# A two-layer decoder on one core: four-bit weights decoded by pairs, ScalarE making the pair values and VectorE copying them by predicate

## The chip, the cores and the metric

The kernel runs on one core of one Trainium2 chip. The metric is the time on the device in microseconds (us), the median of the runs. A core has TensorE (PE in the profile; its weight loads are PEld), VectorE (DVE), ScalarE (ACT), GpSimd (POOL) and SyncE (SP), which here issues every DMA. Engines run their own programs and wait for each other on semaphores.

## The reference

Two decoder layers over 2048 tokens (32 sequences of 64) of width 512, all in float32. Each layer is attention with heads of 16, cross-attention to a context, and a feed-forward part, each added to x and followed by a layer norm. The change touches only the feed-forward part of layer 1, whose weights are given as codes of four bits:

```python
NF4_CODE = jnp.array([-1.0, -0.6961928009986877, ..., 0.0, ..., 0.7229568362236023, 1.0])   # 16 values
def dequant_nf4(q, absmax, shape):
    w = NF4_CODE[q.reshape(-1)]
    w = w.reshape(-1, BLOCK) * absmax[:, None]      # BLOCK = 64
    return w.reshape(shape)
Wg = dequant_nf4(gate_q, gate_absmax, (M, HD))      # M = 1792, HD = 512
Wu = dequant_nf4(up_q, up_absmax, (M, HD))
Wd = dequant_nf4(down_q, down_absmax, (HD, M))
g = jnp.einsum('bsh,mh->bsm', x, Wg)
u = jnp.einsum('bsh,mh->bsm', x, Wu)
h = jax.nn.silu(g) * u
return jnp.einsum('bsm,hm->bsh', h, Wd)
```

The codes lie in HBM as int32, one code to a word.

## The kernel before

All steps are written out by hand into one list by a planner (`Plan`), and each engine's program walks that list and waits on semaphores. The stages follow each other: 0 heads of 16, 1 cross-attention 0, 2 feed-forward 0, 3 heads of 16, 4 cross-attention 1, 5 feed-forward 1. The tokens are split into 4 groups of 512. The hidden dimension of the feed-forward part of layer 1 is split into 7 sets of 256 rows (`FSETS`); a set has three matrices of 128 x 1024 in SBUF (gate, up, down), so there are 21 matrices.

**Stage 5** has 28 tasks (7 sets x 4 groups). Step G1 of a task makes the gate product in the `pp` banks (ScalarE takes Silu from them) and the up product in the `sc` banks (VectorE multiplies the two into `OT`); step G2 makes the down product in the two `ou` banks, tile by tile, and VectorE adds each of its four tiles to X. TensorE may start tile i+2 only when VectorE has added tile i. The order is G1(0), G1(1), G2(0), G1(2), G2(1), and so on.

**Stage 4** has 16 tasks (4 sets x 4 groups; numbered 0 to 15 here). Near the end of a task stand B (scores), D with output tiles 0 and 1, B, D with tiles 2 and 3. Then come T (transposes of the probabilities into the `tr` banks, which ScalarE copies to PT), part 0 of the projections of the task after the next, and C (values), which needs the copies in PT. The projected q goes from a `pp` bank to QT by ScalarE or VectorE by turns; VectorE has the first q when the task just finished has an odd number.

**Decoding.** VectorE decodes the 21 matrices ahead of their use, in small pieces between its other work. A matrix is 16 pieces: one cast of the codes to bfloat16 (`dequantise`, k = 0), then for each of the fifteen codes other than zero a compare and a multiply-add into the float32 accumulator (the first code is one instruction). GpSimd multiplies the finished matrix by its scales (L885) and SyncE loads the codes and scales of the next. `place_dequantising` gives the pieces to steps: 2 to the first D of a stage 4 task and 4 to the second until the 48 of set 0 are used; 4 to the last D of the third set, 3 to each D of the last set; and in stage 5, 3 to each G1 (behind the up product of its first half) and 8 to each G2 (one behind each of the first three adds, five behind the last).

The core of it on VectorE, k > 1:

```python
link(dve.tensor_scalar(dq_e, dq_b, float(code), None, ALU.is_equal))
dve.wait_ge(s_dqe, chain[0])
link(dve.scalar_tensor_tensor(out=acc, in0=dq_e, scalar=float(CODE[code]), in1=acc,
                              op0=ALU.mult, op1=ALU.add))
```

Of the kernel before, what the change touches and what calls it, by code (L numbers as in the profile page):

```python
# [57 lines left out]
                 0.44070982933044434, 0.5626170039176941, 0.7229568362236023, 1.0], np.float32)  # L58
FUTURE = -3.0e38
# [11 lines left out]
CODES_USED = [k for k in range(16) if CODE[k] != 0.0]  # L71
# [45 lines left out]
class Plan:  # L117
# [330 lines left out]
    def place_dequantising(self):  # L448

        at = 0
        first = next(s for s in self.steps if s.kind == "G1")
        freed = max(i for i, s in enumerate(self.steps)
                    if s.kind == "D" and s.task.kind == CROSS1 and s.task.wset == self.last_cross - 1)
        per_set = 3 * (len(CODES_USED) + 1)
        for i, s in enumerate(self.steps):
            limit = per_set if i < freed else 2 * per_set if i < self.steps.index(first) else FSETS * per_set
            count = 0
            if s.kind == "D" and s.task.kind == CROSS1 and not (s.task.last_group and s.tiles[0]):  # L460
                count = 3 if s.task.last_set else 2 if s.tiles[0] == 0 else 4
            elif s.kind == "G1":
                count = 3
            elif s.kind == "G2":
                count = 8
            end = min(at + count, limit)
            s.pieces = (at, end)
            at = end
        assert at == FSETS * per_set


def decoder_kernel(nc, x_tok, x_T, ctx_T, pos, mask, hd_w, cross0_w, c1T, c2T, w1T, w2t, cross1_w,
# [8 lines left out]
    with ExitStack() as ctx:  # L481
# [25 lines left out]
        small = sb("small", [P, 152])  # L507
# [10 lines left out]
        masked = part(1)  # L518
        mx, sums, rinv = part(4, 8), part(4, 8), part(4, 8)
# [18 lines left out]
        PTf = PT[:, :, :].rearrange("p a n -> p (a n)")  # L538
        Ef = E[:, :, :].rearrange("p a n -> p (a n)")
# [19 lines left out]
        dq_e = VBf[:, 512:1024].bitcast(BF16)  # L559
# [100 lines left out]
        s_dqe = sem("dq_equal")  # L660
        s_dqa = sem("dq_added")
# [50 lines left out]

        per_matrix = len(CODES_USED) + 1

        @block.sync
        def _(sp):
# [137 lines left out]
        def _(pool):  # L854
# [3 lines left out]
            pool.wait_ge(s_init, 3)  # L858
# [88 lines left out]
        def _(act):  # L947
# [31 lines left out]
            act.wait_ge(s_init, 3)  # L979
            late = None  # L980
            for st in steps:
# [131 lines left out]
                if st.kind == "G1":  # L1113
# [3 lines left out]
                    for c, u in enumerate(st.gate):  # L1117
                        act.wait_ge(full["pp"], u.n + 1)
                        act.activation(silu[:, task.n % 2, c, :], bank("pp", u)[:, :],  # L1119
                                       ACT.Silu).then_inc(by_act["pp"], 1)  # L1120

        @block.vector
        def _(dve):
# [14 lines left out]
            dve.wait_ge(s_init, 3)  # L1138
            dve.tensor_copy(causal_b[:, :], causal[:, :]).then_inc(s_cb, 1)
            dve.tensor_copy(ident_h[:, :], ident[:, :]).then_inc(s_cb, 1)  # L1140
            chain = [0]

            def dequantise(p):

                m, k = divmod(p, per_matrix)
                s, which = divmod(m, 3)
                acc = dq[s % 3][:, 1024 * which:1024 * which + 1024]

                def link(ins):
                    chain[0] += 1  # L1150
                    ins.then_inc(s_dqe, 1)

                if chain[0]:
                    dve.wait_ge(s_dqe, chain[0])
                if k == 0:
                    dve.wait_ge(s_dqq, 16 * (m + 1))
                    dve.tensor_copy(dq_b, dq_q).then_inc(s_dqb, 1)
                    return
                code = CODES_USED[k - 1]
                if k == 1:  # L1160
                    dve.wait_ge(s_dqb, m + 1)

                    if s >= 3:
                        if which < 2:
                            g1 = gate_tasks[GROUPS * (s - 2) - 1].g1
                            dve.wait_ge(full["pp"], g1.gate[1].n + 1)
                            dve.wait_ge(full["sc"], g1.up[1].n + 1)
                        else:
                            dve.wait_ge(full["ou"], gate_tasks[GROUPS * (s - 2) - 1].g2.ou[-1].n + 1)
                    elif s:  # L1170
                        dve.wait_ge(full["ou"], plan.set_done[n_sets - 3 + s])
                    link(dve.tensor_scalar(acc, dq_b, float(code), float(CODE[code]), ALU.is_equal, ALU.mult))
                    return
                link(dve.tensor_scalar(dq_e, dq_b, float(code), None, ALU.is_equal))  # L1174
                dve.wait_ge(s_dqe, chain[0])
# [596 lines left out]
```

## Time and profile before

| | |
|---|---|
| median of 3 runs | 3742.63 us (3741.68 to 3743.12) |
| the profiled execution, its own time | 3741.92 us |
| its span, first to last instruction | 3740.1 us |
| mean granted TensorE clock | 0.995 |
| busy: PE, PEld, DVE, ACT, POOL | 97%, 58%, 57%, 26%, 27% |
| stage 5, from its first product to its last | 3119.61 to 3726.5 us |

The shares of the busy row are means over stages with different limits. In the groups of rows further down, a row of the timeline gives the start, the duration, the engine, the line, output <- input, the shape and, in square brackets, the idle time before it with what ended it. Matmul durations overlap, so what a matmul costs in a run of many is read from the distance between starts.

### The profile page before, as it was taken

Reading aid. Unit: us, or ns where it says so; the run is one execution under the profiler, and the core shown is the slowest. Engines: PE = TensorE matmul, PEld = TensorE weight load, DVE = VectorE, ACT = ScalarE, POOL = GpSimd, SP = SyncE. Lnnn points to the kernel's source line nnn. Section 1 sums busy time; section 2 is a strip of 40 time slices with the busy share of each in tenths; the row PEclk is TensorE's granted clock in tenths of the full one; section 3 lists DMA queues with packets and bytes.
Section 4 is the critical chain, followed back from the end, with each engine's and each line's share of the span. In section 5 each row is a group of like instructions: output and inputs, shape, how many; then the busy total and the mean of one; then the engine's idle time right before and its main releaser. Section 6 shows DMA issues by size and latency. Waiting matters only on the chain. (4 is left out here: it accounts for less than half of the span.)

```text
span 3740.1 us, 40798 instructions
## 1 busy us (share of the span) xinstructions
PE 3619.9 (97%) x15261; PEld 2155.8 (58%) x15288; DVE 2145.9 (57%) x3441; ACT 955.5 (26%) x1950; POOL 992.5 (27%) x877
## 2 busy tenths in 40 slices
PE   7999999999999999999999899999999999999998
PEld 5665667667667667654444566565666654444443
DVE  5775444444444444544444667655453457999995
ACT  3443222222222222221011255333222222000000
POOL 4554443444344343400000355311110110000000
PEclk9999999999999999999999999999999999999999
DMA  4001000000000000100000100011000000111111
GB/s 179 29 1 40 1 29 1 29 1 29 29 1 29 1 29 1 34 15 12 23 12 18 43 12 1 7 44 33 12 27 1 6 6 17 34 34 34 34 29 45
DMA packets 83583, 89.88 MB, mean 24 GB/s; under 512 B 28320, under 2 KB 59424, under 8 KB 82752
## 3 DMA queue, kind: packets, MB, share of 16 engines
q1 hardware_dynamic: 83392, 87.28, 7.6%
q8 instruction: 126, 2.06, 0.2%
q14 instruction: 65, 0.53, 0.0%
HBM read 83.07 MB, written 4.19 MB: 23 GB/s over the span
## 5 line engine op out<-in xcount | busy, mean ns | idle before, releaser
L1439 PE MATMUL pp<-HT,W 128*128 128x512 f32 (+2 forms) x3904 | 1329.3, 493 | 40.0 <-DMA HT<-x_T 13.9
L1439 PEld LDWEIGHTS pp<-HT,W 128*128 128x128 f32 (+1 forms) x3904 | 629.4, 190 | 626.2 <-issue 606.1
L922 POOL TENSOR_TENSOR E<-E,small 128x512 f32<-128x512 f32 x256 | 264.8, 1056 | 1100.6 <-DVE small L1190 1100.6
L1439 PE MATMUL ou<-W,OT 128*128 128x512 f32 x896 | 405.3, 596 | 9.9 <-DVE X L1348 9.2
L1348 DVE TENSOR_TENSOR X<-X,ou 128x512 f32<-128x512 f32 x320 | 217.1, 683 | 179.8 <-PE ou L1439 179.6
L894 POOL TENSOR_TENSOR SW<-SW,AUX 128x512 f32<-128x512 f32 x160 | 210.4, 1315 | 405.4 <-ACT SW L971 405.3
L970 ACT ACTIVATE SW<-pp 64x512 f32<-64x512 f32 x224 | 123.0, 549 | 727.6 <-PE pp L1439 720.4
L1439 PEld LDWEIGHTS ou<-W,OT 128*128 128x128 f32 x896 | 163.0, 190 | 205.3 <-issue 169.9
L1439 PEld LDWEIGHTS pp<-W,HT 128*128 128x128 f32 x2304 | 267.3, 192 | 17.5 <-issue 15.3
L1439 PE MATMUL pp<-W,HT 128*128 128x128 f32 (+1 forms) x2304 | 269.9, 275 | 0.2 <-DVE QT L1239 0.2
L976 ACT ACTIVATE E<-E 128x512 f32<-128x512 f32 x256 | 156.0, 627 | 408.9 <-DVE E L1290 407.8
L1239 DVE TENSOR_TENSOR QT<-pp,AUX 128x512 f32<-128x512 f32 x128 | 88.2, 689 | 292.8 <-ACT SW L971 292.8
L1288 DVE TENSOR_REDUCE small<-sc 128x8 f32<-128x512 f32 (+1 forms) x256 | 175.9, 687 | 70.9 <-PE sc L1519 36.1
L1176 DVE SCALAR_TENSOR_TENSOR W<-VB,W 128x1024 f32<-128x1024 bf16 x168 | 205.9, 1225 | 5.8
L1439 PE MATMUL ou<-W,PT 128*128 128x512 f32 x448 | 198.7, 596 | 2.6 <-DVE X L1348 1.5
L1187 DVE TENSOR_REDUCE small<-E 128x8 f32<-128x512 f32 (+1 forms) x256 | 169.5, 662 | 24.6 <-ACT E L976 24.6
L1290 DVE TENSOR_TENSOR E<-sc,small 128x512 f32<-128x512 f32 x256 | 177.1, 692 | 8.8
L1332 DVE TENSOR_TENSOR X<-X,ou 128x512 f32<-128x512 f32 x160 | 108.6, 679 | 124.8 <-PE ou L1585 124.8
L942 POOL TENSOR_SCALAR small<-small 128x4 f32<-128x4 f32 x24 | 5.9, 246 | 653.3 <-DVE small L1368 653.3
L1053 ACT ACTIVATE PT<-tr 128x512 f32<-128x512 f32 x256 | 139.2, 594 | 142.1 <-PE tr L1530 141.2
L1119 ACT ACTIVATE PT<-pp 128x512 f32<-128x512 f32 x56 | 33.4, 597 | 538.6 <-PE pp L1439 538.6
L898 POOL TENSOR_TENSOR QT<-QT,SW 128x512 f32<-128x512 f32 x128 | 162.1, 1266 | 11.4 <-DVE QT L1239 1.5
(129 smaller groups left out, 4685.7 us busy)
## 6 DMA issues: line engine op xcount, KB each, us to landing
W<-cross_q SPq DMA_DIRECT2D x8, 1024.0 KB, 5.6
W<-cross_o SPq DMA_DIRECT2D x8, 1024.0 KB, 8.6
HT<-x_T SPq DMA_DIRECT2D x4, 1024.0 KB, 11.8
X<-x_tok SPq DMA_DIRECT2D x4, 1024.0 KB, 15.6
HT<-ctx_T SPq DMA_DIRECT2D x4, 1024.0 KB, 15.9
HT<-ctx_T SPq DMA_DIRECT2D x16, 256.0 KB, 4.9
out<-X SPq DMA_DIRECT2D x4, 1024.0 KB, 4.3
W<-w1T SPq DMA_DIRECT2D x7, 512.0 KB, 4.0
```

What stands on the lines that cost most here:

```text
L894: pool.tensor_tensor(sw3, sw3, sinv, ALU.mult).then_inc(s_swsin, 1)
L898: pool.tensor_tensor(dst, dst, sw3, ALU.add).then_inc(s_rope, 1)
L922: pool.tensor_tensor(e3, e3, rinv[:, n % 4, 0:blocks].unsqueeze(2).to_broadcast([P, blocks, 512 // blocks]), ALU.mult).then_inc(s_prob, 1)
L970: act.activation(SW[0:64, r % 2, 0:n], bank("pp", u)[64:P, 0:n], ACT.Copy)
L976: act.activation(E[:, n % 4, :], E[:, n % 4, :], ACT.Exp, scale=SCALE[unit.task.kind]).then_inc(s_exp, 1)
L1053: act.activation(dst, src, ACT.Copy).then_inc(by_act["tr"], 1)
L1176: link(dve.scalar_tensor_tensor(out=acc, in0=dq_e, scalar=float(CODE[code]), in1=acc, op0=ALU.mult, op1=ALU.add))
L1187: dve.tensor_reduce(sums[:, n % 4, 0:blocks], blocked(E[:, n % 4, :], blocks), AX.X, ALU.add).then_inc(s_sum, 1)
L1288: dve.tensor_reduce(mx[:, n % 4, 0:blocks], blocked(ps[:, :], blocks), AX.X, ALU.max).then_inc(s_max, 1)
L1290: dve.tensor_tensor(blocked(e, blocks), blocked(ps[:, :], blocks), mx[:, n % 4, 0:blocks].unsqueeze(2).to_broadcast([P, blocks, 512 // blo ...
L1348: dve.tensor_tensor(X[:, tile, :], X[:, tile, :], bank("ou", u)[:, :], ALU.add).then_inc(by_dve["ou"], 1)
L1439: ins = pe.matmul(ps, lhsT, rhs, start=i == 0, stop=i == len(pairs) - 1)
```

## The change

A code is written as 2k + b. The value of pair k is CODE[2k] + b * STEP[k], with STEP[k] the difference within the pair. ScalarE makes these values for all 1024 columns, with the lowest bit b of each code as input: pair 0 goes straight into the accumulator, pairs 1 to 7 into one of three buffers in SUM, an array that stages 0 to 3 have finished with. VectorE makes a mask (code >= 2k) and copies pair k into the accumulator where the mask is set, k from 1 to 7. So a matrix is 8 pieces: ScalarE has one instruction in each; VectorE has none for k = 0 and two for each other k. After pair 7 VectorE fetches the next matrix: one bitwise AND of the codes' low halves with 1 (a 16-bit view with step 2) and the cast to bfloat16. GpSimd's multiply by the scales stays; at the start GpSimd sets eight more columns of `small`, which all three engines wait for with the older ones. Seven picks per matrix stand where fifteen codes stood; the pieces are placed anew: 1 or 2 to a D, 2 to a G1, 4 to a G2.

```diff
+PAIRS = 8
...
-        per_set = 3 * (len(CODES_USED) + 1)
+        per_set = 3 * PAIRS
...
-                count = 3 if s.task.last_set else 2 if s.tiles[0] == 0 else 4
+                count = 2 if s.task.last_set or s.tiles[0] else 1
             elif s.kind == "G1":
-                count = 3
+                count = 2
             elif s.kind == "G2":
-                count = 8
+                count = 4
...
+        dq_mask = VBf[:, 512:1024].bitcast(U16)
+        dq_odd = SUMf[:, 3072:3584].bitcast(U16)
+        dq_pair = SUMf[:, 0:3072].rearrange("p (r n) -> p r n", r=3)
...
+            for k in range(PAIRS):
+                pool.memset(even_code[:, k:k + 1], float(CODE[2 * k])).then_inc(s_init, 1)
...
-                        pool.wait_ge(s_dqe, (m + 1) * (2 * len(CODES_USED) - 1))
+                        pool.wait_ge(s_pick, (m + 1) * (PAIRS - 1))
...
+            def pair_values(p):
+
+                m, k = divmod(p, per_matrix)
+                s, which = divmod(m, 3)
+                if k == 0:
+                    act.wait_ge(s_odd, m + 1)
+                    if s >= 3:
+                        if which < 2:
+                            g1 = gate_tasks[GROUPS * (s - 2) - 1].g1
+                            act.wait_ge(full["pp"], g1.gate[1].n + 1)
+                            act.wait_ge(full["sc"], g1.up[1].n + 1)
+                        else:
+                            act.wait_ge(full["ou"], gate_tasks[GROUPS * (s - 2) - 1].g2.ou[-1].n + 1)
+                    elif s:
+                        act.wait_ge(full["ou"], plan.set_done[n_sets - 3 + s])
+                    dst = accumulator(m)
+                else:
+                    n = m * (PAIRS - 1) + k - 1
+                    if n >= 3:
+                        act.wait_ge(s_pick, n - 2)
+                    dst = dq_pair[:, n % 3, :]
+                act.activation(dst, dq_odd, ACT.Identity, bias=even_code[:, k:k + 1],
+                               scale=float(STEP[k])).then_inc(s_pair, 1)
...
+                        if c == 0:
+                            for p in range(*st.pieces):
+                                pair_values(p)
+                elif st.kind in ("D", "G2"):
+                    for p in range(*st.pieces):
+                        pair_values(p)
...
+            def fetch_codes(m):
+
+                dve.wait_ge(s_dqq, 16 * (m + 1))
+                if m:
+                    dve.wait_ge(s_pair, m * PAIRS)
+                dve.tensor_scalar(dq_odd, dq_q.bitcast(U16)[:, ::2], 1, None, ALU.bitwise_and).then_inc(s_odd, 1)
+                dve.tensor_copy(dq_b, dq_q).then_inc(s_dqb, 1)
...
-                link(dve.tensor_scalar(dq_e, dq_b, float(code), None, ALU.is_equal))
-                dve.wait_ge(s_dqe, chain[0])
-                link(dve.scalar_tensor_tensor(out=acc, in0=dq_e, scalar=float(CODE[code]), in1=acc,
-                                              op0=ALU.mult, op1=ALU.add))
+                dve.tensor_scalar(dq_mask, dq_b, 2.0 * k, None, ALU.is_ge).then_inc(s_dqe, 1)
+                dve.wait_ge(s_dqe, n + 1)
+                dve.wait_ge(s_pair, m * PAIRS + k + 1)
+                dve.copy_predicated(accumulator(m), dq_mask, dq_pair[:, n % 3, :]).then_inc(s_pick, 1)
+                if k == PAIRS - 1 and m + 1 < 3 * FSETS:
+                    fetch_codes(m + 1)
```

The order of instructions moves at three places that the prediction speaks of.

VectorE in stage 5, before, from behind an up product (L1413 is the multiply of Silu and up, L1348 an add to X, VB holds the compared codes):

```order
L1174 TENSOR_SCALAR VB<-VB 128x1024
L1176 SCALAR_TENSOR_TENSOR W<-VB,W 128x1024
L1174 TENSOR_SCALAR VB<-VB 128x1024
L1176 SCALAR_TENSOR_TENSOR W<-VB,W 128x1024
L1174 TENSOR_SCALAR VB<-VB 128x1024
L1176 SCALAR_TENSOR_TENSOR W<-VB,W 128x1024
L1413 TENSOR_TENSOR OT<-sc,PT 128x512
L1348 TENSOR_TENSOR X<-X,ou 128x512
L1174 TENSOR_SCALAR VB<-VB 128x1024
L1176 SCALAR_TENSOR_TENSOR W<-VB,W 128x1024
L1348 TENSOR_TENSOR X<-X,ou 128x512
```

The same engine and stage after the change, a stretch with the end of a matrix in it (L1457 and L1392 are the multiply and the add, SUM<-SW is the AND):

```order
L1216 TENSOR_SCALAR VB<-VB 128x1024
L1219 COPY_PREDICATED W<-VB,SUM 128x1024
L1201 TENSOR_SCALAR SUM<-SW 128x1024
L1202 CAST VB<-SW 128x1024
L1457 TENSOR_TENSOR OT<-sc,PT 128x512
L1216 TENSOR_SCALAR VB<-VB 128x1024
L1219 COPY_PREDICATED W<-VB,SUM 128x1024
L1457 TENSOR_TENSOR OT<-sc,PT 128x512
L1392 TENSOR_TENSOR X<-X,ou 128x512
L1216 TENSOR_SCALAR VB<-VB 128x1024
L1219 COPY_PREDICATED W<-VB,SUM 128x1024
L1392 TENSOR_TENSOR X<-X,ou 128x512
```

A G1 now carries at most two pairs of decoding instructions in place of three, and a G2 four in place of eight; the AND and the cast of the next matrix follow straight upon the last pick.

ScalarE in stage 4, before, around the end of a task (E<-E is the exponential, PT<-tr the copy of the transposed probabilities, OT<-ou the values):

```order
L1011 ACTIVATE VR<-pp 128x384
L976 ACTIVATE E<-E 128x512 x4
L1053 ACTIVATE PT<-tr 128x512 x2
L1013 ACTIVATE QT<-pp 96x8x64
L1014 ACTIVATE QT<-pp 32x8x64
```

The same place after the change, task 2, where a new matrix begins in the second D:

```order
L1059 ACTIVATE VR<-pp 128x384
L1000 ACTIVATE E<-E 128x512 x2
L1024 ACTIVATE SUM<-SUM,small 128x1024
L1000 ACTIVATE E<-E 128x512 x2
L1024 ACTIVATE SUM<-SUM,small 128x1024
L1024 ACTIVATE AUX<-SUM,small 128x1024
L1101 ACTIVATE PT<-tr 128x512 x2
```

Pair values (L1024) now stand between the two exponentials and, two of them, between the second one and the copies to PT.

ScalarE in stage 5, where Silu (PT<-pp) stood alone, 56 in a row, after the change:

```order
L1167 ACTIVATE PT<-pp 128x512
L1024 ACTIVATE SUM<-SUM,small 128x1024 x2
L1167 ACTIVATE PT<-pp 128x512
L1024 ACTIVATE SUM<-SUM,small 128x1024 x2
L1024 ACTIVATE W<-SUM,small 128x1024
L1024 ACTIVATE SUM<-SUM,small 128x1024
L1167 ACTIVATE PT<-pp 128x512
```

Six pair values have moved in for each task, two between the two Silus and four behind them.

## Rows read from the trace of the kernel before

**Rows 1.** The page: busy time, and the 40 slices of VectorE and TensorE's clock.

```profile
PE 3619.9 (97%) x15261; PEld 2155.8 (58%) x15288; DVE 2145.9 (57%) x3441; ACT 955.5 (26%) x1950; POOL 992.5 (27%) x877
...
DVE  5775444444444444544444667655453457999995
...
PEclk9999999999999999999999999999999999999999
```

**Rows 2.** Busy time by stretch (us and instructions, PE, PEld, DVE, ACT, POOL, clock).

```profile
3200.00:3300.00 100.00, 98.35 (x227) 42.31 (x226) 97.43 (x124) 5.97 (x10) 8.06 (x3) 1.00 0.11 32
```

**Rows 3.** Who TensorE waited for, 2440 to 3740 us (total, times, longest).

```profile
PE ou L1439 <- DVE X L1348: 12.8, 34, 0.7
PE pp L1439 <- DVE QT L1247: 6.8, 3, 4.3
```

**Rows 4.** Timeline of TensorE in stage 5: the starts of some G1, two G2 tiles.

```profile
3119.61 3.60 PE L1439 MATMUL pp<-HT,AUX 128*128 128x512 f32 x8
...
3201.59 3.60 PE L1439 MATMUL pp<-HT,W 128*128 128x512 f32 x8
...
3305.12 1.98 PE L1439 MATMUL ou<-W,OT 128*128 128x512 f32 x4 [0.55 <-DVE X L1348]
...
3656.63 3.60 PE L1439 MATMUL pp<-HT,AUX 128*128 128x512 f32 x8
...
3677.23 3.60 PE L1439 MATMUL pp<-HT,AUX 128*128 128x512 f32 x8
```

**Rows 5.** Timeline of TensorE in stage 4: its waits for VectorE; clock from 3057 us.

```profile
2616.16 3.67 PE L1439 MATMUL pp<-HT,W 128*96 128x512 f32 x8 [1.28 <-DVE QT L1247]
...
3047.69 1.94 PE L1564 MATMUL ou<-PT,VR 128*96 128x256 f32 x8 [0.78 <-DVE X L1348]
...
3057.32 6.66 PE L1439 MATMUL pp<-HT,W 128*96 128x512 f32 x8 [4.26 <-DVE QT L1247]
...
3057.00:3060.00 3.00, 2.68 (x4) 0.97 (x5) 0.27 (x1) 0.00 (x0) 0.39 (x1) 0.50 0.64 175
```

**Rows 6.** Timeline, 3313 to 3319 us: the end of one matrix, the next begins.

```profile
3313.28 0.69 DVE L1157 CAST VB<-SW 128x1024 bf16<-128x1024 int32 x1
3313.33 2.85 POOL L885 TENSOR_TENSOR AUX<-AUX 128x1024 f32<-128x1024 f32 x1 [29.11 <-DVE AUX L1176]
...
3314.07 2.66 DVE L1172 TENSOR_SCALAR AUX<-VB 128x1024 f32<-128x1024 bf16 x1
...
3316.76 0.43 DVE L1174 TENSOR_SCALAR VB<-VB 128x1024 bf16<-128x1024 bf16 x1
...
3318.48 0.43 DVE L1174 TENSOR_SCALAR VB<-VB 128x1024 bf16<-128x1024 bf16 x1
```

**Rows 7.** VectorE's groups by shape, 2700 to 3740 us (busy, mean ns).

```profile
L1176 DVE SCALAR_TENSOR_TENSOR W<-VB,W 128x1024 f32<-128x1024 bf16 x168 | 205.9, 1225 | 5.8
...
L1174 DVE TENSOR_SCALAR VB<-VB 128x1024 bf16<-128x1024 bf16 x264 | 112.3, 425 | 5.1
L1348 DVE TENSOR_TENSOR X<-X,ou 128x512 f32<-128x512 f32 x152 | 102.6, 680 | 34.9 <-PE ou L1439 34.9
L1413 DVE TENSOR_TENSOR OT<-sc,PT 128x512 f32<-128x512 f32 x56 | 38.4, 685 | 36.7 <-PE sc L1439 36.7
```

**Rows 8.** Groups by shape in other stages, nearest to the new instructions.

```profile
L1285 DVE COPY_PREDICATED sc<-KR,small 128x512 f32<-128x512 uint16 x58 | 40.3, 695 | 124.4 <-PE sc L1512 124.4
...
L1221 DVE TENSOR_SCALAR KR<-PT 128x2048 uint16<-128x2048 int32 x1 | 1.2, 1227 | 7.2 <-DMA PT<-mask 7.2
...
L976 ACT ACTIVATE E<-E 128x512 f32<-128x512 f32 x256 | 156.0, 627 | 408.9 <-DVE E L1290 407.8
...
L1086 ACT ACTIVATE OT<-ou 128x256 f32<-128x256 f32 x64 | 24.5, 383 | 57.1 <-PE ou L1557 56.2
L1011 ACT ACTIVATE VR<-pp 128x512 f32<-128x512 f32 x32 | 19.2, 599 | 75.7 <-PE pp L1439 75.7
```

**Rows 9.** Timeline of ScalarE and TensorE at the end of task 2 of stage 4.

```profile
2561.81 0.63 ACT L976 ACTIVATE E<-E 128x512 f32<-128x512 f32 x1 [0.69 <-DVE E L1290]
...
2561.86 1.04 PE L1530 MATMUL tr<-ident,E 128*128 128x128 f32 x8
...
2562.55 1.08 ACT L1053 ACTIVATE PT<-tr 128x512 f32<-128x512 f32 x2
...
2566.17 1.89 PE L1564 MATMUL ou<-PT,VR 128*96 128x256 f32 x8
```

More of the change, by code:

```diff
@@ L58, with exact_step @@
                  0.44070982933044434, 0.5626170039176941, 0.7229568362236023, 1.0], np.float32)
+def exact_step(low, high):
+    step = np.float32(np.float64(high) - np.float64(low))
+    for near in (step, np.nextafter(step, np.float32(9)), np.nextafter(step, np.float32(-9))):
+        if np.float32(low + near) == high:
+            return near
+    raise ValueError("no step leads from one code to the next")
+STEP = [exact_step(CODE[2 * k], CODE[2 * k + 1]) for k in range(8)]
 FUTURE = -3.0e38
@@ L70 @@
 STAGES = [(0, HD16, 1), (1, CROSS0, 8), (2, "ffn0", FSETS), (3, HD16, 1), (4, CROSS1, 4), (5, "ffn1", FSETS)]
-CODES_USED = [k for k in range(16) if CODE[k] != 0.0]
+PAIRS = 8
 class Use:
@@ L518, in decoder_kernel @@
         masked = part(1)
+        even_code = part(PAIRS)
         mx, sums, rinv = part(4, 8), part(4, 8), part(4, 8)
@@ L659, in decoder_kernel @@
         s_dqb = sem("dq_codes_converted")
-        s_dqe = sem("dq_equal")
-        s_dqa = sem("dq_added")
+        s_odd = sem("dq_odd_codes_ready")
+        s_dqe = sem("dq_mask_ready")
+        s_pair = sem("dq_pair_values_ready")
+        s_pick = sem("dq_pair_picked")
         s_dqd = sem("dq_matrix_done")
@@ L709, in values_free, with accumulator @@
                     eng.wait_ge(full["ou"], old.units[-1].ou[-1].n + 1)
-        per_matrix = len(CODES_USED) + 1
+        per_matrix = PAIRS
+        def accumulator(m):
+            s, which = divmod(m, 3)
+            return dq[s % 3][:, 1024 * which:1024 * which + 1024]
         @block.sync
@@ L750, in load_codes @@
                 if m:
+                    sp.wait_ge(s_odd, m)
                     sp.wait_ge(s_dqb, m)
@@ L879, in _ @@
                     if k == per_matrix - 1:
-                        s, which = divmod(m, 3)
-                        acc = dq[s % 3][:, 1024 * which:1024 * which + 1024]
-                        pool.wait_ge(s_dqe, (m + 1) * (2 * len(CODES_USED) - 1))
+                        acc = accumulator(m)
+                        pool.wait_ge(s_pick, (m + 1) * (PAIRS - 1))
                         pool.wait_ge(s_dqs, 32 * (m + 1))
@@ L977, in exponential @@
                                scale=SCALE[unit.task.kind]).then_inc(s_exp, 1)
-            act.wait_ge(s_init, 3)
+            def pair_values(p):
+                m, k = divmod(p, per_matrix)
+                s, which = divmod(m, 3)
+                if k == 0:
[17 more added lines that the diff above has]
+                               scale=float(STEP[k])).then_inc(s_pair, 1)
+            act.wait_ge(s_init, 3 + PAIRS)
             late = None
@@ L1143, in dequantise @@
             def dequantise(p):
                 m, k = divmod(p, per_matrix)
[L1146 to L1153, printed above, removed]
-                    dve.wait_ge(s_dqe, chain[0])
                 if k == 0:
-                    dve.wait_ge(s_dqq, 16 * (m + 1))
-                    dve.tensor_copy(dq_b, dq_q).then_inc(s_dqb, 1)
+                    if m == 0:
+                        fetch_codes(0)
@@ L1158, in dequantise @@
                     return
-                code = CODES_USED[k - 1]
+                n = m * (PAIRS - 1) + k - 1
+                if n:
+                    dve.wait_ge(s_pick, n)
                 if k == 1:
                     dve.wait_ge(s_dqb, m + 1)
[L1163 to L1173, printed above, removed]
```

10 lines of the change are left out of this document (4 added, 6 removed).

## The prediction

> **What bounds the kernel now.** I read the page first. TensorE is busy 97% of the span at a granted clock of nine tenths or more in all 40 slices, VectorE 57% on average [rows 1]. In the average nothing waits for VectorE. But the slices of VectorE go to 9 in five of the last six, which are stage 5, and the stretch from 3200 to 3300 us has VectorE busy for 97.43 us of 100, ScalarE for 5.97 [rows 2]. The view of waits says who pays: from 2440 us on TensorE waited 12.8 us for the adds to X, in 34 waits none over 0.7 us, and 6.8 us for copies to QT, in three [rows 3]. So in stages 4 and 5 TensorE is the bound, with VectorE so close behind that it holds TensorE up now and then. Before stage 4 the change does nothing.
>
> The waits in that view are short of the whole loss, since TensorE's durations hide some of it. The distance between starts shows it. A task that waits for nothing takes 3677.23 - 3656.63 = 20.60 us (48 matmuls, 0.43 us each). From the G1 at 3201.59 to the one at 3677.23 are 22 tasks in 475.64 us, 21.62 each [rows 4]; free of waits they would take 453.2. **22.4 us** is all that VectorE costs in stage 5, and the most that any relief can give there. From 3119.61 to 3201.59 and behind 3677.23 nothing of the kind is lost. The wait in the middle of a G2, 0.55 us [rows 4], is its usual form: tile 2 waits for the add of tile 0, which stands behind decoding.
>
> In stage 4 TensorE waited for VectorE four times: 1.28 us twice (a second one at 2791.25 like the one shown), 0.78 and 4.26, 7.6 us in sum. Behind the last the granted clock is 0.50, TensorE's lower level, and eight matmuls take 6.66 us instead of about 3.6, 3.0 more [rows 5].
>
> **Why VectorE is at its limit.** Decoding pieces start 1.72 us apart (3318.48 - 3316.76) [rows 6]: a compare of 0.43 and a multiply-add of 1.23 us [rows 7], and a gap. A matrix is 14 such, 24.1 us, and a cast and a first code, 0.69 and about 2.0 us (0.69 alone, 2.66 when GpSimd's multiply by the scales is under way [rows 6]). That is 26.8 us; a task of stage 5 has 11 of 16 pieces, 18.4 us, and 3.7 us of multiplies and adds (two and four, 0.61 to 0.68 each [rows 7]). 22.1 us against TensorE's 20.60: VectorE falls behind until TensorE waits for it.
>
> **The change, part by part.**
>
> The compare becomes a mask with a 2-byte output, same shape, same rate: 0.43 us. A 2-byte integer output runs fast elsewhere (2048 columns from int32 in 1.227 us, two a cycle [rows 8]); at that rate it would be 0.69. The multiply-add becomes a predicated copy. The trace has one, of 512 columns in PSUM, at 695 ns [rows 8], as long as any two-input operation of that size, so one column a cycle; I take the multiply-add's 1.23 us for 1024 columns in SBUF, which the shape and two SBUF inputs make its nearest row. Bounds: 0.69 at two a cycle, 2.3 at one in two cycles. So a piece still costs 1.72 us, with bounds of 1.2 and 2.8, and the gain is in the count: 7 for 14.
>
> At a matrix's end VectorE makes the AND (0.69 at two columns a cycle, 1.23 at one; I take 0.7) and the cast, which now lies where the first code lay and waits for GpSimd's multiply: 2.5 us. A matrix costs 12.0 + 3.2 = 15.2 us. A task has 6 of 8 pieces, 11.4 us, plus 3.7: **15.1 us against 20.60**. VectorE has 5 us to spare per task. Within a G2 the third gap closes: the add of tile 0 ends about 2.4 us into G2, its piece at 4.1, the add of tile 1 at 4.8, and tile 3 needs that at 5.15 (three tiles of 1.72). No matrix ends in the piece behind tile 0: with 40 pieces done ahead of stage 5 and six a task, ends fall behind tile 1 or 3 of a G2, or at the end of a G1. The stage's 22.4 us go entirely. With 128 pieces left at six a task decoding ends some 21 tasks in, about two ahead of before, and each set is whole several tasks before its first G1.
>
> ScalarE makes 168 pair values. From 256 to 512 columns its copies grow from 383 to 599 ns, 0.84 ns a column, so a value of 1024 from SBUF is 627 + 512 * 0.84 = 1057 ns [rows 8]. In stage 5 that is 6.3 us a task on an engine that has 1.2 now. The three buffers let it run ahead of the picks, and a Silu late by a few us hurts nobody: the first is wanted by VectorE 3.43 us later. The Trainium skill, "ScalarE: Activation LUTs", section "What ACT_TABLE_LOAD costs", gives an ACTIVATE with a [128,1] bias as about 280 ns + 0.833 ns a column, 1133 ns by that estimate. By it the stage 4 delay below would be 0.15 us larger at each place, under 1 us in all.
>
> The same skill, "ScalarE: Activation LUTs", section "Rules for kernel authors", speaks against handing additions and multiplications to ScalarE and wants them on VectorE. By it the values would stay on VectorE and the queue effects of stage 4 below would go; the sum with it would be 1 to 4 us lower than mine.
>
> **Stage 4** is where the new instructions can be in somebody's way. GpSimd's products and SyncE's loads keep their order there; ScalarE's queue is strict. Two values of the second D now stand ahead of the copies to PT, on which TensorE's next C waits. At the end of task 2 TensorE's D ends where T starts, at 2561.86, the second exponential ends at 2562.44, the copies take 1.08 and C starts at 2566.17 [rows 9]: 2.6 us to spare for two values of 2.1. So most tasks lose nothing. The exceptions, each an estimate from the same rows' durations:
> - Task 2: pair 0 of a new matrix stands there and waits for the AND, thus for VectorE's last add (about 2562.8, 0.7 behind D with its latency), pick (1.72, to 2564.5) and AND (2565.2). Value to 2566.3, copies to 2567.4: +1.2 us.
> - Task 5: a matrix ends in its first D; AND and blocked cast delay the exponentials by about 1.6 us: +1.0.
> - Task 7: two pieces and AND and cast in the second D, in place of four pieces: its 1.28 stays, +0.2.
> - Task 3: four pieces become two: its 1.28 goes.
> - Task 13: the first D has a matrix's end, the second one piece in place of three; ScalarE's copies to PT come about 3.9 us late where TensorE lost 5.04 (0.78 + 4.26): -1.1. If the clock then holds, another -3.0; I count half, -1.5.
> - Task 14: transposes for layer norm follow T directly and need a bank that ScalarE empties behind its two values: +2.1.
>
> Sum +0.6; call it +1 less what VectorE's shorter first D gives back: **0, between -8 and +6**. The eight settings at the start (the older two took 0.10 us each) lie under the loads, before GpSimd's first use of them at 22 us: nothing.
>
> **Sum.** -22.4 + 0 on a profiled execution of 3741.92 us (span 3740.1) gives 3719.5. That execution is 0.7 us under the median of 3742.63; from the median, 3720.2. Forecast **3720 us**.
>
> **Rivals.**
> 1. The predicated copy in SBUF is slow (one column in two cycles, 2.3 us; a piece of 2.8). For: the only row of it is PSUM with a one-value source. Against: that row is at full rate. VectorE would need 6/8 * (7 * 2.8 + 3.2) + 3.7 = 20.8 us a task, its old tie with TensorE. The add of tile 1 then ends 0.7 us after tile 3 needs it, in most of 21 tasks, and VectorE lags as before: 15 us of the 22.4 return, 3735. The point is a piece of 2.07 us (5.15 - 2.4 - 0.68).
> 2. Slower: ScalarE's queue in stage 4. A value from 2-byte integers with a bias column is in no row. Two of them fit in the 2.6 us of [rows 9] up to 1.3 us each. Beyond, each of the 12 tasks with two values in the second D loses 2 * (d - 1.3). The 22.4 us of stage 5 are eaten at d = 2.2, and at d = 2.6 the time is 3742.6 - 22.4 + 31 = 3751. For: an engine that is 26% busy [rows 1] is no cover where the queue is strict. Against: its per-column rate is the same in all rows shown, and 2.6 would be 2.5 times that.
> 3. The other side of the stage 4 list: VectorE is relieved there more than ScalarE's queue costs, the 7.6 us and the clock's 3.0 all return: 3742.6 - 22.4 - 10.6 = 3710.
> 4. No pair of the decoding was the cause of the waits (it does not do what it says). The add that tile 2 waits for stands behind decoding in the timeline, and tasks behind the last piece have no wait, so I give it next to nothing: 3742.
>
> **How the numbers follow.** My forecast 0.75, rival 1 0.08, rival 2 0.04, rival 3 0.10, rival 4 and others 0.03. The forecast's own spread is 3714 to 3727. To hold 8 in 10 the range takes in rival 3 and reaches two thirds of the way to rival 1: 3710 to 3730. What a measurement of this kernel tells from no change is 0.2%, 7.5 us: 3735 to 3750. Rival 1 ends at that edge, so half of it counts as the same. Faster 0.90, same 0.06, slower 0.04.
>
> **What would show it.** Right: G1 starts of stage 5 20.6 us apart throughout, no wait for the adds to X but the last; VectorE at about 73% in 3200 to 3300, pieces 1.72 us apart; COPY_PREDICATED at 1.23, ScalarE's values at 1.06, 168 of them, ScalarE near 36% there; new waits of TensorE for ScalarE's copies to PT at tasks 2, 5, 13 and 14, 1 to 4 us each, none elsewhere. Wrong: a COPY_PREDICATED of over 1.6 us, periods above 21 us, waits for PT in most tasks of stage 4, or VectorE idle in front of its picks with ScalarE as the releaser, which my account of the three buffers rules out.

## The result, and the profile after

| | before | after |
|---|---|---|
| median of 4 runs, side by side | 3742.77 us (3741.68 to 3743.12) | 3722.45 us (3721.61 to 3723.65) |
| ratio | | 0.9948, 95% [0.9936, 0.9961] |
| span of the profiled execution | 3740.1 us | 3719.8 us |
| stage 4: the transposes near 2440 us to the first G1 (2440.58 to 3119.61; 2441.22 to 3121.74) | 679.03 us | 680.52 us |
| stage 5: first up product to the last (3123.04 to 3708.17; 3125.17 to 3687.86) | 585.13 us | 562.69 us |

The kernel became 20.3 us faster; the interval of the ratio lies wholly below 1. The last two rows are the bookkeeping for everything below. Two starts of TensorE are subtracted, so they also count what TensorE loses inside a run of matmuls. Stage 5 gave back 22.44 us, stage 4 took 1.49; the rest of the span differs by 0.64 ahead of stage 4.

The page after the change; it answers to [rows 1]:

```profile
PE 3610.7 (97%) x15261; PEld 2160.1 (58%) x15288; DVE 1932.5 (52%) x3147; ACT 1132.0 (30%) x2118; POOL 995.0 (27%) x885
...
DVE  5774444444444444554444667544443356677743
```

Of VectorE's last six slices the first five read 6, 7, 7, 7 and 4 where they were 9. The same stretch as in [rows 2], and two short stretches of stage 4 (us and instructions of PE, PEld, DVE, ACT, POOL, then the clock):

```profile
3200.00:3300.00 100.00, 100.00 (x235) 44.23 (x234) 70.70 (x86) 35.57 (x38) 8.13 (x3) 1.00 0.14 39
3051.00:3055.00 4.00, 3.85 (x9) 2.76 (x10) 4.00 (x10) 1.47 (x6) 0.26 (x2) 0.50 0.00 0
...
3098.00:3101.00 3.00, 3.00 (x15) 2.63 (x16) 2.93 (x4) 1.67 (x4) 0.00 (x0) 0.50 0.00 0
```

TensorE is busy without a gap in the first; VectorE has 29 us of 100 to spare. Who TensorE waited for from 2440 us on, as in [rows 3]:

```profile
PE ou L1608 <- ACT PT L1101: 6.7, 4, 4.0
PE tr L1643 <- ACT PT L1101: 4.1, 2, 3.6
...
PE ou L1483 <- DVE X L1392: 0.7, 1, 0.7
```

The 34 waits for adds to X have become one, and those for QT are gone. In their place stand waits for ScalarE's copies to PT. Where they are, in the timeline of TensorE in stage 4:

```profile
2568.26 1.97 PE L1608 MATMUL ou<-PT,VR 128*96 128x256 f32 x8 [1.11 <-ACT PT L1101]
...
2699.57 1.97 PE L1608 MATMUL ou<-PT,VR 128*96 128x256 f32 x8 [0.90 <-ACT PT L1101]
...
3051.15 3.73 PE L1608 MATMUL ou<-PT,VR 128*96 128x256 f32 x8 [3.98 <-ACT PT L1101]
...
3054.67 7.99 PE L1483 MATMUL pp<-HT,W 128*128 128x512 f32 x16
...
3097.83 3.53 PE L1643 MATMUL tr<-ident,X 128*128 128x128 f32 x16 [3.57 <-ACT PT L1101]
```

These are tasks 2, 5, 13 and 14. Behind the two long waits the clock is 0.50, the lower level: eight matmuls of C take 3.73 us in place of 1.89, and sixteen products 7.99 in place of 7.03.

Two things make the copies to PT late. ScalarE at the end of task 13, whose transposes start at 3042.70 us:

```profile
3046.10 0.63 ACT L1000 ACTIVATE E<-E 128x512 f32<-128x512 f32 x1 [10.93 <-DVE E L1334]
...
3047.42 0.63 ACT L1000 ACTIVATE E<-E 128x512 f32<-128x512 f32 x1 [0.69 <-DVE E L1334]
3047.96 1.13 ACT L1024 ACTIVATE W<-SUM,small 128x1024 f32<-128x1024 uint16 x1
...
3049.00 1.13 ACT L1024 ACTIVATE SUM<-SUM,small 128x1024 f32<-128x1024 uint16 x1
```

The two values hold the copies back by 2.08 us, until 3050.04. But the second exponential also starts 4.72 us behind the transposes, where before the change it was 2.96 (3045.40 - 3042.44): ScalarE waits for VectorE, which first makes the AND and a cast that GpSimd's multiply blocks (the rows stand in the last section). In the tasks 2 and 5 VectorE has a part in it too, as the prediction said.

The new instructions by group (busy, mean ns), 2700 to 3740 us:

```profile
L1024 ACT ACTIVATE SUM<-SUM,small 128x1024 f32<-128x1024 uint16 x132 | 144.1, 1137 | 43.2 <-DVE W L1219 27.5 <-DVE AUX L1219 15.7
L1219 DVE COPY_PREDICATED W<-VB,SUM 128x1024 f32<-128x1024 uint16 x84 | 109.9, 1308 | 4.2 <-ACT SUM L1024 1.3
...
L1216 DVE TENSOR_SCALAR VB<-VB 128x1024 uint16<-128x1024 bf16 x132 | 56.0, 424 | 0.8
L1202 DVE CAST VB<-SW 128x1024 bf16<-128x1024 int32 x18 | 51.3, 2852 | 0.0
```

The predicated copy takes 1.308 us, the mask 0.424, a pair value 1.137, the blocked cast 2.85.

### The profile page after: what moved, and what is told of

Read it like the earlier page. It is cut to its first block, busy times and chain, and to the rows that moved or that the text cites. A ratio compares the mean times of both kernels' runs of the same rounds, so it can differ in the third digit from the quotient of the medians.

```text
span 3719.8 us, 40857 instructions
## 1 busy us (share of the span) xinstructions
PE 3610.7 (97%) x15261; PEld 2160.1 (58%) x15288; DVE 1932.5 (52%) x3147; ACT 1132.0 (30%) x2118; POOL 995.0 (27%) x885
## 4 chain that ended last, share of the span: by engine, by line
PE 91%; DVE 4%; ACT 2%; issue 1%; POOL 1%; DMA 0%; SPq 0%; POOLq 0%; DVEq 0%; ACTq 0%; another core or an unknown queue 0%
PE pp L1483 42%; PE ou L1483 17%; PE ou L1629 10%; PE sc L1483 5%; PE sc L1548 3%; PE sc L1556 3%; PE tr L1574 3%; PE ou L1591 2%; PE ou L1608 2%; PE sc L1563 1%; PE ou L1601 1%; PE sc L1672 1%; PE tr L1643 1%; PE sc L1550 1%; DVE X L1419 1%
## 5 line engine op out<-in xcount | busy, mean ns | idle before, releaser
L1483 PE MATMUL ou<-W,OT 128*128 128x512 f32 x896 | 397.8, 593 | 0.6 <-ACT OT L1134 0.6
L1392 DVE TENSOR_TENSOR X<-X,ou 128x512 f32<-128x512 f32 x320 | 216.8, 683 | 218.6 <-PE ou L1483 218.1
L1024 ACT ACTIVATE SUM<-SUM,small 128x1024 f32<-128x1024 uint16 x147 | 160.8, 1137 | 43.2 <-DVE W L1219 27.5
L1134 ACT ACTIVATE OT<-ou 128x512 f32<-128x512 f32 (+2 forms) x256 | 125.1, 515 | 80.0 <-PE ou L1601 56.2
## 6 DMA issues: line engine op xcount, KB each, us to landing
X<-x_tok SPq DMA_DIRECT2D x4, 1024.0 KB, 14.7
```

Of the source, the lines that this page charges most:

```text
L1024: act.activation(dst, dq_odd, ACT.Identity, bias=even_code[:, k:k + 1], scale=float(STEP[k])).then_inc(s_pair, 1)
L1392: dve.tensor_tensor(X[:, tile, :], X[:, tile, :], bank("ou", u)[:, :], ALU.add).then_inc(by_dve["ou"], 1)
L1483: ins = pe.matmul(ps, lhsT, rhs, start=i == 0, stop=i == len(pairs) - 1)
```

## The experiments

Ten more kernels ran. Each was timed beside the kernel before on its own chip (its medians there: 3742.20, 3741.54 and 3742.05 us), so the ratios are the safe comparison. The stage columns are distances between two starts of each profiled execution, read as above; stage 4 starts at the same transposes in all of them.

| kernel | median us | ratio to before, 95% | stage 4 | stage 5 |
|---|---|---|---|---|
| before | 3742.77 | | 679.03 | 585.13 |
| changed | 3722.45 | 0.9948 [0.9936, 0.9961] | 680.52 | 562.69 |
| half_codes | 3709.92 | 0.9909 [0.9894, 0.9924] | 669.89 | 562.69 |
| pick_twice | 3775.70 | 1.0092 [1.0074, 1.0109] | 702.84 | 597.49 |
| mask_twice | 3735.02 | 0.9977 [0.9967, 0.9988] | 686.48 | 568.94 |
| value_twice | 3742.51 | 0.9997 [0.9988, 1.0007] | 701.58 | 562.69 |
| values_on_vector | 3726.81 | 0.9961 [0.9948, 0.9975] | 677.32 | 571.22 |
| values_behind | 3721.81 | 0.9950 [0.9937, 0.9962] | 680.86 | 562.69 |
| spread | 3708.43 | 0.9910 [0.9894, 0.9925] | 666.65 | 562.68 |
| spread_behind | 3709.48 | 0.9915 [0.9902, 0.9929] | 667.32 | 562.69 |
| spread_mask_twice | 3715.26 | 0.9928 [0.9911, 0.9944] | 666.66 | 569.66 |
| spread_mask_late | 3708.15 | 0.9908 [0.9893, 0.9922] | 666.66 | 562.73 |

The theory under test: stage 5's gain is VectorE's relief and nothing else, and stage 4 comes out even because the relief there is spent again on ScalarE's strict queue. The main rival: the new instructions themselves, the predicated copy above all, decide the time.

**half_codes: only VectorE's relief.** The kernel before, with seven of the fifteen codes; the other eight are left out, so its weights are not the reference's:

```diff
-CODES_USED = [k for k in range(16) if CODE[k] != 0.0]
+CODES_USED = [k for k in range(16) if CODE[k] != 0.0][:7]
```

with 1 or 2 pieces in a D, 2 in a G1 and 4 in a G2, as in the change.

> The kernel before with only seven of the fifteen codes decoded on VectorE (the other eight are left out, so the weights are not the reference's) and with the piece counts of the changed kernel: VectorE's relief without any value on ScalarE. Theory: stage 5 loses its 22.4 us of waits as in the changed kernel, and stage 4 is free of both VectorE's old waits and of the new ones for ScalarE's copies: 3742.8 - 22.4 - 10 = 3710 us. Rival (ScalarE's values cost nothing, what is left in stage 4 is its own): 3720 to 3724 us.

Measured 3709.92. Relief without ScalarE's work gives 22.44 us in stage 5, to the hundredth what the change gave there, and 9.1 in stage 4, where the change gave nothing. Rival 3 of the prediction (3710) is thus the time of this kernel. Against it the change lost 10.6 us in stage 4. These are not ScalarE's values alone: half_codes also has no AND and no blocked cast ahead of the exponentials of task 13.

**value_twice: the strict queue.** Each pair value is computed twice, the second time over the first:

```diff
+                act.activation(dst, dq_odd, ACT.Identity, ...).then_inc(s_again, 1)
+                act.wait_ge(s_again, p + 1)
                 act.activation(dst, dq_odd, ACT.Identity, ...).then_inc(s_pair, 1)
```

> The changed kernel with each of ScalarE's pair values made twice (same output). A value now takes 2.3 us. Theory: in stage 4 ScalarE's queue is strict, two values fit between the second exponential and the copies to PT up to 1.3 us each, beyond that each of 12 tasks loses 2 * (2.3 - 1.3) = 2 us: 3722 + 24 = 3746 us, a few us more if the clock falls; stage 5 unchanged at 20.60 us a task. Rival (ScalarE is 30 to 36% busy, so its room covers it): 3722 to 3726 us.

Measured 3742.51, and the whole of the loss is in stage 4 (+21.1 us); stage 5 is unmoved, though ScalarE is busy there for 68.20 us of 100 where it was 35.57 (3200 to 3300 us). ScalarE at the end of task 13:

```profile
3063.93 1.13 ACT L1025 ACTIVATE W<-SUM,small 128x1024 f32<-128x1024 uint16 x1
3065.10 1.15 ACT L1028 ACTIVATE W<-SUM,small 128x1024 f32<-128x1024 uint16 x1
3066.15 1.13 ACT L1025 ACTIVATE SUM<-SUM,small 128x1024 f32<-128x1024 uint16 x1
3067.32 1.15 ACT L1028 ACTIVATE SUM<-SUM,small 128x1024 f32<-128x1024 uint16 x1
3068.38 1.07 ACT L1105 ACTIVATE PT<-tr 128x512 f32<-128x512 f32 x2
```

Four values stand ahead of the copies to PT, and TensorE:

```profile
3069.49 3.72 PE L1612 MATMUL ou<-PT,VR 128*96 128x256 f32 x8 [6.35 <-ACT PT L1105]
```

The wait was 3.98 us in the changed kernel; two more values add 2.4. The loss is uneven. Twelve tasks have two pieces in the second D; TensorE loses time at eight of them (0, 1, 2, 5 and 11 to 14), next to nothing at 3, 4, 6 and 7. An engine busy for 35% of the span gave away all that VectorE had won.

**values_on_vector: the same values on the other engine.** VectorE makes each value with one multiply and add ahead of its mask, and ScalarE has nothing of it:

```diff
-                act.activation(dst, dq_odd, ACT.Identity, bias=even_code[:, k:k + 1], scale=float(STEP[k])).then_inc(s_pair, 1)
...
+                dve.tensor_scalar(dq_pair[:, n % 3, :], dq_odd, float(STEP[k]), float(CODE[2 * k]), ALU.mult, ALU.add).then_inc(s_pair, 1)
```

> The changed kernel with the pair values made on VectorE too (one operation with multiply and add each, same output), nothing on ScalarE: what the rule to keep such work on VectorE would have. A value takes 0.72 us, a piece 2.5, a task 0.75 * (8 * 0.72 + 7 * 1.8 + 3.5) + 3.7 = 20.1 us. Theory: VectorE is just under 20.60, but tile 3 of G2 waits 0.4 us for the add of tile 1 in most of 21 tasks, 8 us lost in stage 5; in stage 4 ScalarE's waits go, about 8 us: 3722 us, between 3716 and 3730. Rival (20.1 us is under 20.60, so stage 5 loses nothing): 3714 us.

Measured 3726.81. The value costs 0.69 us on VectorE against 1.14 on ScalarE, but VectorE is the engine with the deadlines. What TensorE waited for, 2440 us on:

```profile
PE ou L1466 <- DVE X L1375: 4.9, 17, 0.7
PE ou L1591 <- DVE X L1375: 3.8, 1, 3.8
PE tr L1626 <- ACT PT L1077: 3.0, 2, 2.7
```

Stage 4 is 3.2 us shorter than in the change, since the waits for PT go down but one for VectorE's add of 3.8 and one for QT of 1.5 come. Stage 5 is 8.5 longer: in sixteen of its tasks a G2 lasts 7.40 us to the next step where it lasted 6.87. The cheaper instruction on the fuller engine is 5 us slower by the spans (3724.8 against 3719.8), and each of its four runs is slower than each of the changed kernel's. It shows one more thing: with no value on ScalarE at all, stage 4 is still 10.7 us longer than in spread below, so ScalarE's queue is not the only cause there.

**pick_twice and mask_twice: a piece made longer.** In the first each predicated copy runs twice, in the second each mask:

```diff
+                dve.tensor_scalar(dq_mask, dq_b, 2.0 * k, None, ALU.is_ge).then_inc(s_again, 1)
+                dve.wait_ge(s_again, n + 1)
                 dve.tensor_scalar(dq_mask, dq_b, 2.0 * k, None, ALU.is_ge).then_inc(s_dqe, 1)
```

> The changed kernel with each predicated copy made twice (the second writes the same values again, so the output is the same). Theory: stage 5 gained because VectorE's time per task fell below TensorE's 20.60 us. A piece now takes 0.43 + 2 * 1.31 and gaps, 3.1 us; a task 0.75 * (7 * 3.1 + 3.5) + 3.7 = 22.6 us, so VectorE is over TensorE again: periods of 22 to 22.6 us in some 20 tasks, 30 to 40 us back in stage 5 and some 5 in stage 4: 3755 to 3765 us. Rival (the gain came from fewer and better placed pieces, not from VectorE's time): pieces and places are those of the changed kernel, 3722 to 3725 us.

> The changed kernel with each mask made twice (same output). A piece takes 2.2 us, a task 18 us, under 20.60. Theory with the two banks of the down product: the add of tile 1 ends 2.4 + 2.2 + 0.7 = 5.3 us into G2 and tile 3 needs it at 5.15, so 0.1 to 0.3 us is lost in most of 21 tasks, and 1 us in stage 4: 3724 to 3728 us, with waits for the adds to X in the middle of G2. Rival (only the mean per task counts): 3722 to 3723 us and no such waits.

Both cost more than expected. pick_twice (3775.70) overloads VectorE in stage 5: in the changed kernel VectorE has 70.70 us of work in 100, 14.6 in a task of 20.60; 5.25 more copies of 1.31 make that 21.5, before the gaps between them. Its G2 are also longer by at least 1.26 us in 21 tasks, most of it in the way found further down; this run does not part the two. From 3500 to 3600 us:

```profile
3500.00:3600.00 100.00, 92.21 (x213) 39.87 (x212) 97.23 (x105) 34.53 (x36) 10.21 (x4) 1.00 0.15 42
```

mask_twice is the surprise. VectorE is busy for 83.36 us of 100 there, which leaves room, and the view of waits shows 0.9 us for the adds to X, yet stage 5 is 6.25 us longer. Where that hides, the last two kernels show. Stage 4 is 6.0 us longer too, where 1 was expected: the waits for PT grow from 10.8 us to 14.7 and one for QT of 1.05 comes, though ScalarE's work is the same, so here it is VectorE that is late.

**spread: fewer pieces at the end of a stage 4 task.** One piece in every D of the first three sets, none in the last set:

```diff
-                count = 2 if s.task.last_set or s.tiles[0] else 1
+                count = 0 if s.task.last_set else 1
```

> The changed kernel with another placing of the pieces alone: one to each D of the first three sets of stage 4, none to the last set (2 or 1 and 2 before), so that stage 5 starts with 24 pieces done, not 40, and at most one pair value stands ahead of the copies to PT. Theory: the waits for ScalarE's copies at tasks 2, 5, 13 and 14 (1.1 + 0.9 + 4.0 + 2.4 us over what was there) and the low clock behind the third (2.8) go, about 11 us: 3711 us; stage 5 stays at 20.60 us a task, since six pieces a task keep each set ahead of its use. Rival (decoding moved into stage 5 crowds it, or the waits come from something else): 3720 us or more.

Measured **3708.43**, the best of all together with one further down: 14 us faster than the change, 0.991 [0.9894, 0.9925] of before. Stage 4 falls to 666.65. Against it the kernel before lost 12.4 us there and the changed one 13.9. Rows account for 13.4 of the 13.9: 10.8 us of waits for PT less the 1.3 that spread keeps, 2.8 for the low clock behind 3051 us (3.73 - 1.89 and 7.99 - 7.03) and 1.05 behind 3097, where the sixteen transposes and the step to C take 3.37 us and took 2.32 before. Stage 5 begins with 24 pieces done in place of 40 and still loses nothing. In TensorE's timeline the place of the 3.98 us reads:

```profile
3043.20 3.60 PE L1483 MATMUL pp<-HT,W 128*128 128x512 f32 x8
3046.64 1.89 PE L1608 MATMUL ou<-PT,VR 128*96 128x256 f32 x8
3048.36 7.03 PE L1483 MATMUL pp<-HT,W 128*128 128x512 f32 x16
```

No wait, and no fall of the clock. But spread takes sixteen of 40 pieces out of stage 4, and with them VectorE's picks as well as ScalarE's values. It shows what the placing cost, not which engine's part of a piece did it.

**values_behind and spread_behind: move the values, not their number.** The values of a second D are issued behind the copies to PT instead of ahead of them, in the changed kernel and in spread:

```diff
                         act.activation(dst, src, ACT.Copy).then_inc(by_act["tr"], 1)
+                    for p in range(*behind_copies):
+                        pair_values(p)
...
+                elif st.kind == "D" and st.task.kind == CROSS1 and st.tiles[0]:
+                    behind_copies = st.pieces
```

> The changed kernel with one move in ScalarE's queue alone: the pair values of the second D of a stage 4 task are made behind the next copies to PT, not ahead of them. Theory: strict order is what costs; copies come 2.2 us sooner, the waits at tasks 2, 5 and 14 go, the one at task 13 falls from 4.0 to about 1.8 and the clock holds: 9 us less, 3713 us. Rival (VectorE then waits for the later values in its picks and brings q to QT late, a wait of the old kind): 3718 to 3725 us with VectorE idle before its picks.

> Both the other placing of the pieces and the values behind the copies to PT. Theory: with one piece to a D no wait is left for the move to take away, so it adds nothing to the other placing: 3711 us, within 2 us of it. Rival (a single value ahead of the copies still costs): 2 to 4 us less than the placing alone.

values_behind missed: 3721.81, no gain; stage 4 is 0.3 us longer. Three of its places in TensorE's timeline:

```profile
2519.62 1.14 PE L1649 MATMUL tr<-ident,X 128*128 128x128 f32 x8 [1.90 <-ACT HT L1149]
2521.50 6.67 PE L1489 MATMUL pp<-HT,W 128*128 128x512 f32 x8 [0.73 <-issue]
...
2794.77 3.67 PE L1489 MATMUL pp<-HT,W 128*96 128x512 f32 x8 [1.10 <-DVE QT L1297]
...
3052.99 3.50 PE L1614 MATMUL ou<-PT,VR 128*96 128x256 f32 x8 [2.56 <-DVE X L1398]
```

The waits changed their names. Two values now stand ahead of the copies to HT, the next thing that TensorE wants from ScalarE, and eight matmuls behind that wait run at the lower clock (6.67 us in place of 3.60). At 3052.99 the copies to PT are early enough, but C now waits for VectorE's add, late by the same AND and blocked cast: that part of the 3.98 us was never ScalarE's. In spread, where each D has one value at most, the move changes nothing: 3709.48.

**spread_mask_twice and spread_mask_late: load or place.** Stage 4 of spread has none of the waits that came with the change, so a loss in stage 5 stands alone. Both have every mask twice; the second has no piece behind tile 0 of a G2:

```diff
-                        if st.kind == "G2":
-                            pieces(st, i, i + 1 if i < 3 else 8)
+                        if st.kind == "G2" and i:
+                            pieces(st, i - 1, i if i < 3 else 8)
```

> The version with one piece in each D of stage 4 (3708.4 us), with each mask written twice. A piece of VectorE is then 2.2 us (0.45, 0.45 and 1.31), over the point of 2.07 us that rival 1 of the prediction named: behind tile 0 of a G2 it makes the add of tile 1 later than tile 3 needs it, by about 0.4 us in each task that has such a piece, three tasks of four. Place theory: with 24 tasks that carry pieces, 18 times 0.39 = 7 us in stage 5, nothing in stage 4, whose D have one piece: 3715 to 3717. Rival, the loss of the doubled mask lay in stage 4 and its view: 3709.

> The same kernel with the doubled masks, but in each G2 no piece behind tile 0: one behind tile 1, one behind tile 2, two behind tile 3. VectorE's work in a task is the same to the instruction. Place theory: no add that TensorE waits for stands behind a piece any more within its own G2, the distance between tasks is 20.60 us again, 3709, within 2 us. Rival, load: VectorE's sum in a task decides, and the time is that of the kernel above, 3715 to 3717.

3715.26 against 3708.15 with the same instructions: place, not load. One G2 of spread_mask_twice (VectorE's two adds, TensorE, and its weight loads):

```profile
3204.42 7.42 PE L1486 MATMUL ou<-AUX,OT 128*128 128x512 f32 x16
...
3206.41 0.69 DVE L1395 TENSOR_TENSOR X<-X,ou 128x512 f32<-128x512 f32 x1 [1.09 <-PE ou L1486]
...
3209.13 0.67 DVE L1395 TENSOR_TENSOR X<-X,ou 128x512 f32<-128x512 f32 x1
...
3209.85 0.30 PEld L1486 LDWEIGHTS ou<-AUX,OT 128*128 128x128 f32 x2 [0.95 <-DVE X L1395]
```

And of spread_mask_late:

```profile
3202.56 7.03 PE L1486 MATMUL ou<-AUX,OT 128*128 128x512 f32 x16
...
3204.55 0.69 DVE L1395 TENSOR_TENSOR X<-X,ou 128x512 f32<-128x512 f32 x1 [1.09 <-PE ou L1486]
3206.20 0.69 DVE L1395 TENSOR_TENSOR X<-X,ou 128x512 f32<-128x512 f32 x1 [0.96 <-PE ou L1486]
```

The add of tile 1 starts 2.72 us behind that of tile 0 in the first and 1.65 in the second. TensorE's sixteen matmuls take 7.42 us instead of 7.03 without an idle gap in the row: the lost 0.39 us sits in the row's duration, and the wait shows at the weight load, not at the matmul. Eighteen tasks of 0.39 are 7.0 us, the measured 6.98; in mask_twice sixteen are 6.25.

The changed kernel was close to this. Its G2 that begins at 3258.65:

```profile
3260.64 0.69 DVE L1392 TENSOR_TENSOR X<-X,ou 128x512 f32<-128x512 f32 x1 [1.09 <-PE ou L1483]
...
3262.90 0.68 DVE L1392 TENSOR_TENSOR X<-X,ou 128x512 f32<-128x512 f32 x1
...
3263.63 0.36 PEld L1483 LDWEIGHTS ou<-W,OT 128*128 128x128 f32 x2 [0.49 <-DVE X L1392]
```

The distance of the adds is 2.26 us, and the weight load already waits. A distance longer by 0.46 lost 0.39, so by this estimate 0.07 us were left. Two other kernels give the same: in values_on_vector the adds start 2.86 us apart and a G2 is 0.53 longer, in pick_twice 3.60 apart and 1.26 longer, which leaves 0.07 and 0.08.

## Why the prediction was right, and where its steps missed

**Stage 5, -22.4 us: as predicted**, to 0.04 us. The measure by starts of G1 [rows 4] gave the size, the view of waits [rows 3] would have given little more than half. In the changed kernel the G1s from 3203.71 us on start 20.60 us apart, and half_codes shows the same 562.69 us without ScalarE's part.

**The piece of 1.72 us.** The mask is 0.42 as said. The copy takes 1.308 us, not the 1.23 of [rows 7]: 6% over its nearest row, inside the bounds. Two pieces in a row start 1.79 us apart (3037.85 and 3039.64). In a G2, where an add follows, the piece takes 1.65. That mis-sizing cost no time.

**Rival 1's point was mis-sized.** The prediction let the piece grow to 2.07 us before tile 3 would be late, 0.35 over its 1.72. The doubled masks put the point at about 1.72 in a G2 (1.65 and the 0.07 left). Two terms were off. The add of tile 1 ends 4.93 us into the G2 (3262.90 + 0.68 - 3258.65) and has 0.07 left, so TensorE needs it at about 5.0 and not at 5.15, since the weight load of tile 3 stands between the add and the product. And the add of tile 0 ends 2.68 us into the G2, not 2.4 (3260.64 + 0.69 - 3258.65). So the forecast of stage 5 stood on 0.07 us of slack where it spoke of a third of a microsecond; that it came out to 0.04 us was in part luck. With a copy 0.1 us longer than it is, 0.03 would have been lost in each of sixteen tasks. No run has rival 1's copy of 2.3 us. Its 15 us agree with an estimate from the slack: 0.92 us in each of sixteen tasks.

**A pair value: 1.137 us, not 1.057.** The trace's own groups, extended by column [rows 8], were 0.08 short. The Trainium skill, "ScalarE: Activation LUTs", section "What ACT_TABLE_LOAD costs", gives 1133 ns by estimate for this form, and the trace agrees with it within 4 ns.

**The rule to keep add and multiply on VectorE missed here.** The prediction put the sum by it 1 to 4 us lower. values_on_vector came out 5 us higher by its span. It credited the queue effects of stage 4 and set nothing against them in stage 5, where the values lengthen the piece behind tile 0: VectorE has 5 us to spare in a task but 0.07 us within a G2. The Trainium skill, "ScalarE: Activation LUTs", section "Rules for kernel authors", argues from the time of one element, and on that the trace agrees (0.69 against 1.14 us for 1024 columns); the two kernels differ by whose queue has a deadline.

**Stage 4, 0 predicted, +1.5 measured**, place by place:

| task | predicted | in the trace |
|---|---|---|
| 2 | +1.2 | 1.11 |
| 3 | 1.28 goes | gone |
| 5 | +1.0 | 0.90 |
| 7 | 1.28 stays, +0.2 | gone |
| 13 | copies to PT 3.9 late; half of the clock's 3.0 comes back | 3.98; clock 0.50, 2.8 lost |
| 14 | +2.1 | 3.57 - 1.16 = +2.4, and 1.05 for the clock |

Missed: task 7, where TensorE no longer waits (the doubled masks bring 1.05 us back at 2794.62, so little was to spare); the clock of task 13, which fell behind a wait of 3.98 as it had behind one of 4.26 [rows 5], so counting half of it back had no ground in the rows; and the fall at task 14. Gains and losses nearly cancel: the zero came out in sum by terms that were partly wrong, and that is luck.

Rival 3's time, 3710, was not this kernel's: spread reached it with one piece to a D, while values_on_vector, with the values off ScalarE's queue, did not. Rival 2 was right that the queue is strict: value_twice, 2.22 us a value, lost 21.1 us in stage 4. Its formula (12 tasks, 2 * (d - 1.3)) gives 22 for that, but not in this way: eight tasks lost time and not twelve, at task 13 alone 2.4 us more of a wait, and the low clock added its part. The agreement of the sums is luck.

What stays open: value_twice adds to ScalarE's work alone, but no run takes its values away and leaves VectorE as it was, so how the 13.9 us that the placing cost divide between the two engines is not shown. The profiled execution of pick_twice (3787.39) is 12 us longer than its others; its stage 4 starts 8.65 us later than the changed kernel's, though the program ahead of it is the same, and the cause was not followed.

## What to carry to other kernels

Give work to an engine by the deadline behind it in its queue, not by how busy it is. With ScalarE at 30% and VectorE at 52% of the span, pieces of decoding placed by twos ahead of what TensorE wanted cost 14 us; placed one at a time they cost nothing. When two kernels differ by microseconds, subtract starts of TensorE over a whole stage, and look at what its weight loads wait for: a loss of 0.39 us a task was in no wait of a matmul. Before the margin of a deadline is believed, lengthen the piece in front of it by a known amount.

## What the runs showed of the hardware

- A predicated copy of 128 x 1024 float32 in SBUF with a 2-byte mask takes 1.308 us, a multiply-add of the same shape 1.225 [rows 7]. Making the mask, from bfloat16 to 2-byte integers, takes 0.424.
- The bitwise AND over a 2-byte view with step 2 takes 0.68 us for 1024 columns. At 3041.29 us it began 0.19 us before GpSimd's multiply by the scales and was not held up; the cast behind it took 2.85 us in place of 0.69:

```profile
3041.29 0.68 DVE L1201 TENSOR_SCALAR SUM<-SW 128x1024 uint16<-128x1024 uint16 x1
3041.48 2.71 POOL L909 TENSOR_TENSOR W<-W,AUX 128x1024 f32<-128x1024 f32 x1 [5.94 <-DVE W L1219]
3041.89 2.85 DVE L1202 CAST VB<-SW 128x1024 bf16<-128x1024 int32 x1
```

The Trainium skill, "SBUF — State Buffer", section "Who interferes with whom", has VectorE's casts and GpSimd share a pair of ports that one of them holds for a whole instruction, so the later one is blocked; the trace agrees (the cast ends 0.5 us behind the multiply).

- Waits of TensorE of 2.56, 3.57 and 3.98 us were each followed by some microseconds at clock 0.50 to 0.57; so were two waits of 1.90 and 0.73 us with 1.2 us between them (0.59). Behind waits of 0.90, 1.11 and 1.10 us the durations are those of the full clock. Where the clock fell, the wait cost 1 to 3 us more than it showed. But the length of the wait alone does not decide: in values_on_vector a wait of 2.70 us was followed by the full clock,

```profile
3095.38 1.15 PE L1626 MATMUL tr<-ident,X 128*128 128x128 f32 x8 [2.70 <-ACT PT L1077]
...
3095.40:3099.00 3.60, 3.40 (x22) 2.71 (x23) 3.53 (x7) 2.77 (x6) 1.71 (x2) 1.00 0.00 0
```

and in half_codes waits of 1.36, 1.57 and 0.69 us between 3083 and 3096 us were enough for a clock of 0.50 (3095 to 3099 us). What else decides is not shown.
